# Earlier and later weight splits, and products on a spare bank ahead of each stage, in an eight-stage transformer kernel

## The edit

`WARM[i]` products stand in front of stage i's two transposes, `WARM_TURNED[i]` (new) behind them; two attentions with an output product get 4 products before and 1 behind the transposes of their result. In stage 2 the products in front wait for the last variance of stage 1. The splits move: ScalarE makes the high halves of pieces 0 to 3 inside stage 0, of 4 to 7 in quarters inside stage 1; GpSimd makes the low halves of 0 and 1 in stage 0 ahead of its power, of 2 to 5 in stage 1, of 6 and 7 in stage 2 in four parts each, behind that attention's first shifts. Some loads change order.

```diff
-WARM = (0, 0, 0, 4, 2, 2, 0, 12)
+WARM = (0, 9, 13, 11, 10, 2, 9, 16)
+WARM_TURNED = (0, 3, 2, 3, 2, 2, 2, 3)
+WARM_OUT = (4, 1)
-def ln_tensor(nc, k, pe, i, prep=()):
+def ln_tensor(nc, k, pe, i, prep=(), after=None):
     for p in prep:
         p.tensor(pe)
+    if after is not None:
+        pe.wait_ge(after, 8)
     if WARM[i]:
         warm_up(nc, k, WARM[i])
...
+    if WARM_TURNED[i]:
+        warm_up(nc, k, WARM_TURNED[i])
-    def make_lo(self, nc, pool, p):
+    def make_lo(self, nc, pool, p, parts=1):
...
+        for part in range(parts):
+            a, b = n * part // parts, n * (part + 1) // parts
+            ins = nc.gpsimd.tensor_tensor(self.k.w_lo[:, at + a:at + b], self.k.ring[:, p % RING, a:b], self.k.w_hi[:, at + a:at + b],
+                                          ALU.subtract)
+        ins.then_inc(self.s_lo, 1)
# Loads.sync: "gating" goes behind pieces 6, 7; pieces 4, 5 ahead of place_keys
# mlstm, scalar
             nc.scalar.activation(dT[r % 2][:, N:W3], lg[:, N:W3], ACT.Exp, bias=aT[:, 1, r:r + 1]).then_inc(s_d, 1)
-        for p in range(2):
-            L.make_hi(nc, act, p)
+            if r:
+                L.make_hi(nc, act, r - 1)
+        L.make_hi(nc, act, NH - 1)
# mlstm, pool
+        for p in range(2):
+            L.make_lo(nc, pool, p)
         pool.wait_ge(s_ss, 1)
         nc.gpsimd.tensor_tensor(ss, ss, k.mhalf[:, 0:T * NH], ALU.pow).then_inc(s_rs, 1)
-        L.make_lo(nc, pool, 0)
# normed_experts, scalar
-        L.make_hi(nc, act, 2)
...
-                    L.make_hi(nc, act, 3 + i // 8, i // 2 % 4, 4)
+                    L.make_hi(nc, act, 4 + i // 8, i // 2 % 4, 4)
...
-        L.make_hi(nc, act, 7)
# normed_experts, pool
-        for p in (1, 2):
-            L.make_lo(nc, pool, p)
...
-            if e % 2:
-                L.make_lo(nc, pool, 3 + e // 2)
-        L.make_lo(nc, pool, 7)
+            if e in (0, 1, 3, 5):
+                L.make_lo(nc, pool, 2 + (e + 1) // 2)
# attention_stage, pool (stage 2: pieces (6, 7), after = stage 1's s_var)
+        if pieces:
+            pool.wait_ge(a.s_nm, a.b_nm + 1)
+        for p in pieces:
+            k.loads.make_lo(nc, pool, p, 4)
# projected_attention_stage and latent_stage, tensor
         a.tensor(pe)
+        warm_up(nc, k, WARM_OUT[0])
...
         ins.then_inc(s_tp, 1)
+        warm_up(nc, k, WARM_OUT[1])
```

More of the change, by code:

```diff
@@ L157, in make_hi @@
             ins.then_inc(self.s_hi, 1)
-    def make_lo(self, nc, pool, p):
+    def make_lo(self, nc, pool, p, parts=1):
         _, _, n, at = self.pieces[p]
         pool.wait_ge(self.s_hi, p + 1)
-        nc.gpsimd.tensor_tensor(self.k.w_lo[:, at:at + n], self.k.ring[:, p % RING, 0:n], self.k.w_hi[:, at:at + n],
-                                ALU.subtract).then_inc(self.s_lo, 1)
+        for part in range(parts):
[3 more added lines that the diff above has]
+        ins.then_inc(self.s_lo, 1)
     def need(self, pe, tag, col):
@@ L177, in sync @@
             self.piece(nc, sp, p)
-        for name, dst in (("l0f_aux", k.aux["l0f"]), ("l0f_dn", k.dn["l0f"]), ("gating", k.gating), ("l2x", k.w["l2x"])):
+        for name, dst in (("l0f_aux", k.aux["l0f"]), ("l0f_dn", k.dn["l0f"]), ("l2x", k.w["l2x"])):
             self.whole(nc, sp, name, dst, d[name])
+        for p in (RING, RING + 1):
+            self.piece(nc, sp, p)
         attentions[0].place_keys(nc, sp)
-        for p in range(RING, 2 * RING):
+        for p in (RING + 2, RING + 3):
             self.piece(nc, sp, p)
-        for name, dst in (("l2m", k.w["l2m"]), ("l3x", k.w["l3x"]), ("l1f_dn", k.dn["l1f"])):
+        for name, dst in (("gating", k.gating), ("l2m", k.w["l2m"]), ("l3x", k.w["l3x"]), ("l1f_dn", k.dn["l1f"])):
             self.whole(nc, sp, name, dst, d[name])
@@ L514, in normed_experts @@
         "up", "hidden", "residual", "summed", "var", "rstd", "gates_tp", "gates_T", "beta")]
-    s_dn = k.l0f_downs
+    s_dn, k.l0f_var = k.l0f_downs, s_var
     bank = lambda e, b: k.ps[:, b, 0:N]
@@ L1429, in choice_vector, with attention_stage @@
         dve.wait_ge(self.s_sel, 1)
-def attention_stage(nc, k, a, add, prep=()):
+def attention_stage(nc, k, a, add, prep=(), pieces=(), after=None):
     def tensor(pe):
-        ln_tensor(nc, k, pe, a.ln, prep)
+        ln_tensor(nc, k, pe, a.ln, prep, after)
         a.tensor(pe)
@@ L1655, in program @@
         stages = [mlstm(nc, k, early[0]), normed_experts(nc, k, 1, early[1:]),
-                  attention_stage(nc, k, att[0], 2, [ContextChoice(nc, k, att[1], att[2:], (0, 1))]),
+                  attention_stage(nc, k, att[0], 2, [ContextChoice(nc, k, att[1], att[2:], (0, 1))], (6, 7), k.l0f_var),
                   gated_stage(nc, k, 3, gated[0], late[0:1]),
```

## What the kernel has to compute

```python
x = x + tanh(g_xattn[0]) * _L0_xattn(layernorm(x), ctx, ...)   # mLSTM heads, 4 of 32
x = x + tanh(g_ffn[0])   * _L0_ffn(layernorm(x), ...)          # 8 experts of 512, gelu, top 2
x = x + tanh(g_xattn[1]) * _L1_xattn(layernorm(x), ctx, ...)   # 16 heads of 8, softmax
x = x + tanh(g_ffn[1])   * _L1_ffn(layernorm(x), ...)          # 32 experts + shared, swiglu, top 4
x = x + tanh(g_xattn[2]) * _L2_xattn(layernorm(x), ctx, ...)   # argmax context token, then 16 heads
x = x + tanh(g_ffn[2])   * _L2_ffn(layernorm(x), ...)          # attention on itself, then 8 experts
x = x + tanh(g_xattn[3]) * _L3_xattn(layernorm(x), ctx, ...)
x = x + tanh(g_ffn[3])   * _L3_ffn(layernorm(x), ...)          # 8 experts + shared, relu^2
```

## Where the time went without the edit

| what | value |
|---|---|
| time, median of 3 runs | 300.19 us (299.94 to 300.84) |
| profiled execution: its own time, span of its slowest core | 298.86 us, 297.1 us |
| busy share: PE, VectorE, ScalarE, GpSimd | 78%, 60%, 47%, 20% |
| mean granted TensorE clock, that core | 0.873 |
| chain that ended last: PE, VectorE, issue, ScalarE, GpSimd | 50%, 25%, 14%, 7%, 2% |
| TensorE idle at L109 until VectorE's `xn` | 25.2 us, 6 times, longest 12.0 us |
| `warm_up` products (L99) | 36, median 379 ns |

### Its profile

One profiled execution on the slowest core, in us unless ns is written; L12 is line 12 of the kernel. 1 busy time (PEld: TensorE's weight loads), 2 busy tenths in 40 slices (PEclk: granted clock), 3 DMA queues, 4 the chain that ended last, 5 costly groups with the idle time before them and its releaser, 6 DMA issues.

```text
span 297.1 us, 4507 instructions; the slowest of 8 cores (295.4 to 297.1 us)
## 1 busy us (share of the span) xinstructions
PE 232.3 (78%) x1649; PEld 166.1 (56%) x1649; DVE 176.8 (60%) x508; ACT 140.3 (47%) x264; POOL 58.5 (20%) x61
## 2 busy tenths in 40 slices
PE   6889279990288869999996688796776895878685
PEld 2478159990134447999994344464443594534365
DVE  2625756899779266465555796228780545594383
ACT  2327579890044625767801356223634750366140
POOL 6002654767300000445802000000000000000000
PEclk9965779998579989999997779859799799599979
DMA  7999114497400000095000000000000000000000
GB/s 139 315 330 305 37 45 190 146 301 277 141 0 0 2 0 2 13 301 193 12 0 0 0 0 2 2 0 9 9 3 4 25 10 0 0 2 0 3 1 18
DMA packets 7103, 21.08 MB, mean 71 GB/s; under 512 B 1188, under 2 KB 3620, under 8 KB 6440
## 3 DMA queue, kind: packets, MB, share of 16 engines
q1 hardware_dynamic: 7080, 20.78, 22.5%
HBM read 19.99 MB, written 0.13 MB: 68 GB/s over the span
## 4 chain that ended last, share of the span: by engine, by line
PE 50%; DVE 25%; issue 14%; ACT 7%; POOL 2%; DMA 1%; SPq 0%; POOLq 0%; DVEq 0%; ACTq 0%
PE ps L491 13%; PE ps L757 9%; DVE small L1311 5%; PE ps L1134 4%; PE ps L535 3%; PE ps L1174 3%; PE ps L1160 3%; PE ps L1109 2%; DVE PH L636 2%; PE ps L732 2%; DMA ctx<-in_ctx 1%; PE ps L109 1%; POOL rstd L91 1%; PE ps L425 1%; ACT P L1273 1%
## 5 line engine op out<-in xcount | busy, mean ns | idle before, releaser
L1311 DVE TENSOR_REDUCE small<-ps 128x2 f32<-128x512 f32 x64 | 41.4, 686 | 5.2 <-PE ps L1134 5.0
L1273 ACT ACTIVATE P<-ps 128x1024 f32<-128x1024 f32 x32 | 31.3, 1021 | 20.2 <-PE ps L1160 20.2
L162 POOL TENSOR_TENSOR w_lo<-ring,w_hi 128x1024 f16<-128x1024 f32 (+1 forms) x17 | 34.8, 2051 | 24.0 <-ACT ring L155 24.0
L491 PE MATMUL ps<-x_hi,w_hi 128*128 128x256 f16 x129 | 37.7, 292 | 1.8 <-POOL w_lo L162 1.1
L491 PE MATMUL ps<-x_lo,w_hi 128*128 128x256 f16 x129 | 37.7, 292 | 0.0
L491 PE MATMUL ps<-x_hi,w_lo 128*128 128x256 f16 x129 | 37.7, 292 | 0.0
L91 POOL TENSOR_TENSOR rstd<-rstd,minus_half 128x2 f32<-128x2 f32 x8 | 5.6, 697 | 160.0 <-DVE rstd L80 159.9
L1134 PE MATMUL ps<-KZ,Qs 128*128 128x256 f16 x128 | 26.1, 310 | 10.6 <-DVE small L1311 7.5
L757 PE MATMUL ps<-w_down,PH 128*128 128x128 f32 x224 | 29.8, 278 | 0.8 <-DVE PH L849 0.6
L757 PEld LDWEIGHTS ps<-w_down,PH 128*128 128x128 f32 x224 | 27.2, 192 | 2.1 <-DVE PH L849 1.2
L829 DVE SCALAR_TENSOR_TENSOR P<-ps,PL 128x512 f32<-128x512 f32 (+1 forms) x23 | 15.5, 679 | 17.6 <-PE ps L491 16.0
(11 more groups left out here) (263 smaller groups left out, 423.0 us busy)
## 6 DMA issues: line engine op xcount, KB each, us to landing
ring<-in_l1f_up SPq DMA_DIRECT2D x9, 512.0 KB, 6.2
w_down<-in_l1f_dn SPq DMA_DIRECT2D x1, 2304.0 KB, 17.2
ring<-in_l0f_up SPq DMA_DIRECT2D x4, 512.0 KB, 9.5
w_down<-in_l0f_dn SPq DMA_DIRECT2D x1, 2048.0 KB, 20.6
l0f_aux<-in_l0f_aux SPq DMA_DIRECT2D x1, 1108.0 KB, 14.3
gating<-in_gating SPq DMA_DIRECT2D x1, 1056.0 KB, 22.3
w_down<-in_l2f_dn SPq DMA_DIRECT2D x1, 1024.0 KB, 8.8
ring<-in_l2f_up SPq DMA_DIRECT2D x2, 512.0 KB, 8.1
```

The source lines that it names most:

```text
L162: nc.gpsimd.tensor_tensor(self.k.w_lo[:, at:at + n], self.k.ring[:, p % RING, 0:n], self.k.w_hi[:, at:at + n], ALU.subtract).then_inc(self ...
L491: ins = nc.tensor.matmul(out, w[:, at:at + P], x[:, :], start=(n == 0), stop=(n == 2))
L1273: nc.scalar.activation(k.P32[:, u % 4, :], s, ACT.Exp, scale=self.scale).then_inc(self.s_ex, 1)
L1311: nc.vector.tensor_reduce(self.mx[:, g % 2, :, j], k.ps[:, j % 2, :].rearrange("p (t n) -> p t n", t=T), X_AXIS, ALU.max).then_inc(self.s_ ...
```

## A guess before measuring

VectorE at the joints between stages and TensorE at half clock in the heads behind them were taken as the bounds; 300.2 - 4.5 (splits) - 7 (clock) = 288.7 us, between 283.5 and 296.0.

## Measured

The edit saved 3.0% of the run time.

The kernel takes 290.98 us (290.59 to 291.73, 4 runs) against 300.06 us of the kernel before beside it (299.31 to 300.84): 0.970 of the time, 95% interval 0.967 to 0.973. The profiled execution took 290.92 us, its slowest core spans 289.1 us (before: 298.86 and 297.1). Of all executions told here one, of 303.84 us in the last experiment, is left out of ranges and ratios, since one die of the chip ran at a lower clock in it.

A forecast was written before the change was run, and what follows sets the result against it.

The forecast's parts named there:

- the splits were to give 4.5 us: Moving GpSimd's splits off the ends of stages 0 and 1, less their cost in stage 2: about -4.5 us.
- the clock was to give 7: TensorE leaving half clock in expert and attention heads, plus products still queued when their operand arrives: about -7 us.
- Both splits leave the end of stage 1, which gives back about 3.7 us: End of stage 1: two GpSimd splits of 4.29 us stretch VectorE's operations; moving them gives back about 3.7 us.
- At the end of stage 0, 1.8 us back: End of stage 0: L378 takes 2.35 us before the split behind the power; splitting earlier gives 1.8 us back.
- In stage 2 the split parts cost about 1 us: Stage 2: the moved work returns in eight short parts beside maxima that read PSUM, costing about 1 us.
- Three expert stages begin at half clock and lose 1.3 us each, about 4 us: Expert starts of stages 3, 5, 7: 18 products take 3.30 us instead of about 1.97; about 4 us in all.
- Attention heads, about 1 us for each of four: Argmax and other attention heads: low clock, VectorE sets part of the pace; about 1 us each, 4 us in all.
- Products still in the queue give back about 1 us: Products still in TensorE's queue when their operand arrives: about 1 us given back.
- strongest way to the other side: Half-clock fillers delay transposes about 1 us at seven joints, moved splits stall stage 2's VectorE 4 us: about 304 us; slower 0.07.

The follow-up runs named there:

- the last experiment: The changed kernel with 12 products in front of stage 7, none behind its transposes, and none around the output product of stage 5's attention: 290.73 us, ratio 0.967.

## Afterwards

### Why the prediction was right, and where it was not

The forecast was 288.7 us (283.5 to 296.0); the kernel took 290.98 against 300.06. Direction, size and range were right, in part by luck: the splits were to give 4.5 us and gave 4.6 to 6.8, by way of one gain and one loss that were not foreseen, while the clock was to give 7 and gave 3 to 3.6.

**The main cause is the moved splits.** With them alone and the old products the kernel took 294.05 us against 300.85, 6.8 us less; in the two profiled executions, of which that of the kernel before was its quickest, the difference is 4.6 us. With the new products alone it took 297.24 us, 3.6 us less. By stage, the splits shorten stage 0 by 1.7 us and stage 1 by 4.4 us and lengthen stage 2 by 2.7. Stage 3 was 1.3 us shorter in that kernel too, though no split was moved in or out of it: on half of the cores TensorE's clock did not fall in its head.

**"Both splits leave the end of stage 1, which gives back about 3.7 us": right, to the tenth.** The two VectorE operations that took 2.48 and 1.96 us beside GpSimd's splits take 0.61 and 0.16 us without them. Such an operation is held until the split ends, so the 0.15 us one waits as long as a large one (1.96 us). The Trainium skill says this in "SBUF — State Buffer", section "Who interferes with whom": a VectorE instruction with two SBUF inputs contends with a GpSimd instruction that reads SBUF, and whichever issues first blocks the other fully; `tensor_reduce` never contends on this chip. The traces agree: L636 and L631 have two SBUF inputs and stretch to the split's end, while the maxima, which reduce from PSUM, took 2.54 us for four both beside a split and away from it.

**What the forecast left out: two splits at the start of stage 1.** A routing operation of 0.17 us took 1.60 beside them, and TensorE stood 1.10 us for their result. From the stage's start to VectorE's first statistics of an expert's result it was 12.9 us before, 12.1 with the splits moved alone and 11.5 with the products in front as well. That is the rest of stage 1's gain of 5.0 us.

**"At the end of stage 0, 1.8 us back": right.** The operation behind the power went from 2.35 to 0.42 us.

**"In stage 2 the split parts cost about 1 us": the first failed step, a size.** The forecast put the parts beside maxima that read PSUM and did not ask which other operations of VectorE lie among them. Three short operations that compute the shifts read SBUF only and wait for parts: 1.70 us in place of 0.54, and 1.2 us in all until the shifts are there. That alone would be near the forecast. But the late shifts leave TensorE idle, so that on four of eight cores its clock falls to 1.2 GHz for most of the next 4 us, and there the parts cost 2.6 us. With the second piece split only behind those shifts, stage 2 went from 29.11 to 26.98 us (medians) and the kernel from 290.98 to 288.51.

**"Three expert stages begin at half clock and lose 1.3 us each, about 4 us": the second failed step, a mechanism.** It was right for stage 3, which went from 52.11 to 50.79 us. In stages 5 and 7 the products got faster as forecast (18 in 2.1 us in place of 3.30 in stage 5), but the gates from VectorE's routing come last there: in stage 5 they were ready 3.4 us behind the first product before and after, and TensorE then stood 1.31 us waiting for them. With the products alone stage 7 ran at full clock throughout and took 18.21 us, against 18.31 before with 4 us at 0.57 in its head: the slow head had cost 0.1 us, not 1.3.

A faster head also moves the idle time forward, and in the changed kernel the clock then fell in the down products behind it, which are on the way to the end. That cost stage 7 1.2 us on six of eight cores. In stage 5 it took back what the attention in front had gained: 57.4 us on a core whose clock fell there, 55.75 on one whose clock did not, 57.45 before. What decides whether it falls there stays open: stage 7 with the same products took 18.2 us on all eight cores of one kernel, and 19.4 on six of eight in another. The Trainium skill, "TensorE: Matmul & The Clock Gate", section "What's actually happening", says that the gate's watch on TensorE's activity does not start over with the kernel, so that the place of a change of level varies. The spread over cores would fit that; no run here was made to show it.

**"Attention heads, about 1 us for each of four": right in sum.** Stage 6 gained 1.34 us in every kernel that had the products and stage 4 0.5. Stage 2's head gained 1.3 (26.98 us with the second piece split later, 28.27 before), which the split parts took back. In stage 5 the experts' first product came 37.0 us behind the stage's start in place of 38.5 on five of eight cores, and 0.5 us sooner on the others.

**"Products still in the queue give back about 1 us", and in the strongest way to the other side hold up the transposes by 1 us at each of seven joints: small.** In the changed kernel the products had ended 0.1 to 1.7 us before the norm was ready at six of the seven joints on every core; only at stage 2, on four cores, did they hold the transposes up, by 0.5 to 0.8 us. The other half of that way, 4 us lost by the parts in stage 2, came with 1.2 to 2.6.

### What to carry to other kernels

Before moving GpSimd work off the critical path, list VectorE's operations where it will land. In these traces `tensor_tensor` and `scalar_tensor_tensor` with two SBUF inputs and short `tensor_scalar` operations waited for the GpSimd instruction to end (0.17 us became 0.72 beside a split for a `tensor_scalar` of 128x2), while batch-norm statistics (0.49 us) and reductions from PSUM kept their length. Where the wait leaves TensorE idle and its clock then falls, the price can double: 1.2 us became 2.6 here. Count a half-clock stretch as a loss only if TensorE is what ends the wait behind it; where another engine's chain does, full clock buys idle time. Filler products pay when they reach up to the moment the operand comes: in front of stage 2 they gave 0.1 us when they ended 3.01 us too early, and held the transposes up where they ran late. So their number is tied to the length of the other engine's work and must be set again when that changes.

### What was not expected of the hardware

The clock of the same stage with the same instructions differs between cores of one execution: in the changed kernel stage 5 took 55.75 us on core 3 and 57.4 on core 2, stage 7 18.2 us on cores 3 and 5 and 19.4 on the other six. The cores of this execution ended within 284.2 to 289.1 us, and the time is that of the slowest. The kernel before has such a spread too: 295.4 to 297.1 us in its profiled execution, but 295.1 to 299.1 in another.
